# Order of first-layer and second-layer products in the expert steps of an audio tower on one core

### What does this kernel compute?

```python
h = _L0_tok_ref(x, ...)                       # 8 x 375 x 256
h = h + _L0_attn_ref(_layernorm(h), ...)      # projections, convolution, scan, projection
h = h + _L0_ffn_ref(_layernorm(h), ...)
...
# in _L0_ffn_ref: E, H = 8, 1024
probs = jax.nn.sigmoid(x_flat @ Wg + bg)
weights = probs * (probs > THRESHOLD)
h = jax.nn.relu(jnp.einsum('td,edh->eth', x_flat, W1) + b1[:, None, :])
expert_out = jnp.einsum('eth,ehd->etd', h, W2) + b2[:, None, :]
combined = jnp.einsum('te,etd->td', weights, expert_out)
```

### Which lines change?

In each step the second-layer products are issued ahead of the step's first-layer product, and no longer behind it. The chores stay in front of both. The waits, the buffers, the number of matmuls and the programs of the other engines stay as they are.

```diff
                         chore(b, t)
                         if more:
                             chore_ahead(b + 1, t)
+                    seconds(f, s, old)
                     first(f, par, s)
-                    seconds(f, s, old)
                 release()
```

### What did one profiled run look like?

One profiled execution on the slowest core, in us unless ns is written; L12 is line 12 of the kernel. 1 busy time (PEld: TensorE's weight loads), 2 busy tenths in 40 slices (PEclk: granted clock), 3 DMA queues, 4 the chain that ended last, 5 costly groups with the idle time before them and its releaser, 6 DMA issues.

```text
span 1411.8 us, 27299 instructions
## 1 busy us (share of the span) xinstructions
PE 1209.2 (86%) x8444; PEld 874.9 (62%) x8444; DVE 1108.3 (79%) x1996; ACT 1092.8 (77%) x2019; POOL 1106.0 (78%) x1072
## 2 busy tenths in 40 slices
PE   6113245999999999999999999999999999999997
PEld 4012123676767676667677776767676776777775
DVE  3889959898899889997989799988999899920000
ACT  2878655788878888788888887888878888966675
POOL 1587674898789878987889779987898889975554
PEclk8555556999999999999999999999999999999999
DMA  8384523434243424442543334342444244400000
GB/s 263 103 253 148 164 54 100 110 92 96 71 118 100 98 67 118 107 99 52 125 117 88 78 91 123 91 101 63 119 103 93 57 107 109 104 2 12 1 1 12
DMA packets 98998, 134.55 MB, mean 95 GB/s; under 512 B 9700, under 2 KB 96167, under 8 KB 98846
## 3 DMA queue, kind: packets, MB, share of 16 engines
q1 hardware_dynamic: 92286, 122.23, 34.4%
q10 hardware_dynamic: 6560, 10.49, 2.3%
HBM read 128.84 MB, written 3.84 MB: 94 GB/s over the span
## 4 chain that ended last, share of the span: by engine, by line
PE 37%; issue 21%; POOL 21%; ACT 5%; DVE 4%; DMA 1%; POOLq 1%; ACTq 0%; DVEq 0%
PE O L568 16%; PE Z L554 16%; POOL y L1265 8%; POOL fa L1277 7%; POOL fa L1288 4%; PE C L403 2%; DVE hs L1111 1%; ACT fa L782 1%; DVE V L1101 1%; ACT decay L761 1%; PE C L420 1%; PE C L470 1%; DMA brow<-bc_kept 1%; ACT fa L780 1%; POOL w_lo L1315 1%
## 5 line engine op out<-in xcount | busy, mean ns | idle before, releaser
L568 PE MATMUL O<-w_hi,fa 128*128 128x256 f16 x3072 | 577.7, 273 | 19.4 <-POOL fa L1277 19.3
L1277 POOL TENSOR_TENSOR fa<-fa 128x375 f16<-128x375 f32 x512 | 448.7, 888 | 141.8 <-ACT fa L782 140.4
L1101 DVE TENSOR_TENSOR_SCAN V<-decay,V 128x375 f32<-128x375 f32 x512 | 476.7, 931 | 42.5 <-ACT decay L761 42.3
L1265 POOL TENSOR_TENSOR y<-y,hs 128x750 f32<-128x750 f32 x256 | 422.2, 1649 | 102.6 <-DVE hs L1111 102.3
L780 ACT ACTIVATE fa<-Z,hb_s,zs 128x375 f32<-128x375 f32 x512 | 345.0, 674 | 126.5 <-PE Z L554 126.0
L568 PE MATMUL O<-w_lo,fa 128*128 128x256 f16 x1536 | 419.3, 273 | 0.0
L568 PEld LDWEIGHTS O<-w_hi,fa 128*128 128x128 f16 x3072 | 301.1, 98 | 93.5 <-POOL fa L1277 33.1
L782 ACT ACTIVATE fa<-Z,hb_s,zs 128x375 f16<-128x375 f32 x512 | 345.7, 675 | 2.2 <-PE O L568 2.2
L761 ACT ACTIVATE decay<-dl,chan_s 128x374 f32<-128x374 f32 x512 | 285.0, 616 | 10.8 <-DVE V L1101 10.3
L1095 DVE TENSOR_TENSOR V<-brow,V 128x375 f32<-128x375 f32 x512 | 268.9, 525 | 15.5 <-DMA brow<-bc_kept 15.1
L1111 DVE TENSOR_TENSOR hs<-crow,V 128x375 f32<-128x375 f32 x512 | 273.5, 534 | 3.8 <-DMA crow<-bc_kept 3.5
(11 more groups left out here) (161 smaller groups left out, 978.7 us busy)
## 6 DMA issues: line engine op xcount, KB each, us to landing
brow<-bc_kept SPq DMA_DIRECT2D x256, 187.5 KB, 3.1
crow<-bc_kept SPq DMA_DIRECT2D x256, 187.5 KB, 3.1
x_tok<-in_x SPq DMA_DIRECT2D x42, 125.0 KB
xu<-in_x_t SPq DMA_DIRECT2D x21, 250.0 KB, 3.5
fa<-in_w ACTq DMA_DIRECT2D x4, 1024.0 KB, 6.4
w_hi<-in_w ACTq DMA_DIRECT2D x3, 1024.0 KB, 7.3
w_lo<-in_w ACTq DMA_DIRECT2D x3, 1024.0 KB, 11.0
out<-fa SPq DMA_DIRECT2D x8, 375.0 KB
```

The costliest lines, as they stand in the source:

```text
L568: last = mm(O[:, b, cols], hp[hq][:, s % HR, t * P:t * P + 128], w2p[wp][:, e, j, :], start=(j == 0 and n == 0 and t != 1), stop=(j == HJ ...
L1101: v.tensor_tensor_scan(drv[:, h, :], decay[:, n % DR, h, :], drv[:, h, :], 0.0, ALU.mult, ALU.add).then_inc(S["scan_done"], 1)
L1265: g.tensor_tensor(y[:, :, :], y[:, :, :], hs[:, n % SL, :, :], ALU.add).then_inc(S["y_added"], 1)
L1277: g.tensor_tensor(hp[1][:, s % HR, 0:T], h32[:, s % HR, :], hp[0][:, s % HR, 0:T], ALU.subtract).then_inc(S["lo_done"], 1)
```

### How fast was the old version?

| what | value |
|---|---|
| median of the timed runs | 1412.09 us |
| profiled execution, its own time | 1413.6 us |
| its span | 1411.8 us |
| TensorE matmul busy (PE) | 1209.2 us, 86% |
| weight load busy (PEld) | 874.9 us, 62% |
| VectorE busy (DVE) | 1108.3 us, 79% |
| ScalarE busy (ACT) | 1092.8 us, 77% |
| GpSimd busy (POOL) | 1106.0 us, 78% |

### What happened to the run time?

Run time went up by 4.9%.

The changed kernel takes 1481.91 us (median of 4 runs, 1480.19 to 1482.59) against 1412.25 us for the kernel before in the same session: 69.7 us slower, ratio 1.0487 with a 95% interval of 1.0475 to 1.0499. The prediction had the direction right and the size wrong by a factor of 2.3 (1570 us, range 1515 to 1620).

What follows compares the result with a forecast made beforehand. The prediction took TensorE to bound the kernel; 1412 us plus 125 us of waits for the emptied accumulator plus 34 us for GpSimd's subtraction made 1571 us, predicted as 1570 us, range 1515 to 1620.

Steps and rivals of the forecast that it cites:

- That TensorE bounds the kernel and nothing is removed: Where the change acts, TensorE is busy 145.0 of 150 us; the counts of first-layer and second-layer groups stay.
- That the emptying is triggered by the first-layer product: At a new expert, ScalarE empties the accumulator after that step's activations; 0.97 us of TensorE work covers it, before 2.9.
- The price of that wait where the scan runs: At each new expert's first second-layer product, 2.0 us of waiting for the emptied accumulator, 56 times, with ScalarE late.
- The second term: TensorE's second-layer products wait longer for GpSimd's subtraction: 0.6 us per expert net, 34 us in all.
- TensorE has no idle time that could absorb either: On TensorE, neither the accumulator waits (125 us) nor the subtraction waits (34 us) can be absorbed by idle time.
- The first term: Waits of new experts' first second-layer products for the emptied accumulator: 56 times 2.0 and 8 times 1.6, 125 us.
- The rival: ScalarE and GpSimd mostly run ahead, so only existing idle time and chore waits are shuffled: 1405 us; chance of faster 0.03.

### Why the direction was right and the size was not

The words first: in each of an expert's eight steps TensorE forms a first-layer product, ScalarE applies two activations to it, GpSimd subtracts the two, and three steps later TensorE adds the second-layer product to the expert's accumulator, which ScalarE empties between two experts. Chores are TensorE's work for other parts of the model between the steps. A gap is the time from one matmul's start to the next beyond the usual distance.

The main cause of the 70 us (1412.3 to 1481.9 us) is the wait of each expert's first second-layer product for the emptied accumulator. In the changed kernel the gaps ahead of these 64 products are 83.3 us, before they were 2.7. With ScalarE emptying the accumulator ahead of that step's activations, and TensorE in the changed order, the time fell from 1481.9 to 1430.5 us. With TensorE in the old order and only this wait brought in, by emptying one step later, the kernel took 1484.8 us, of which a few us may be a lower clock.

- **That TensorE bounds the kernel and nothing is removed: right.** Its busy time is 1212.4 us after and 1209.2 before, and the added gaps (66.9 us) are the added stretch (67.6 us).
- **That the emptying is triggered by the first-layer product that the change puts behind the old expert's last second-layer product, and that 0.97 us of work is left to cover it: right.** In the last batch, without the scan, a wait of 1.6 us was forecast. The gaps there are 12.6 us for 8 experts, 1.57 each. In the kernel before, the same product started 0.39 us after the emptying had ended and did not wait for it.
- **The price of that wait where the scan runs, 2.0 us for each of 56 experts: the first step that failed.** The gaps are 1.25 us on average. Two things were mis-sized. ScalarE was taken to be late by 0.4 us more than in the quiet stretch, but the emptying ends 2.62 us after the trigger in the changed kernel, against 2.5 us in the quiet stretch. (In the kernel before it ends 2.80 us after, and also with the order of before and the emptying one step later; that TensorE's wait lets ScalarE catch up is therefore not shown.) And the chores that TensorE has in those two steps were left out: the waiting product starts 2.72 us after the trigger, of which 0.97 is the first-layer product and 1.25 the gap, so 0.50 us is chores. The forecast for all 64 was 125 us, the gaps are 83, which is 81 more than before.
- **The second term, 34 us more of waits for GpSimd's subtraction, since TensorE has less work of its own between a first-layer product and the second-layer product that uses it: the place right, the sum wrong.** The forecast put the waits behind GpSimd's three additions for an expert. There, ahead of an expert's sixth product, the gaps rose from about 8.5 to 21 us; ahead of the others they fell. In all, the gaps ahead of second-layer products other than the first rose by 5.5 us only, from 22.8 to 28.3. With the accumulator emptied early they were 46.2 us, and with the wait alone in the old order 2.7: GpSimd catches up while TensorE stands at the accumulator. With the changed order in five steps of eight, none of them around the emptying, these gaps were 42.0 us and the kernel took 1426.9 us, 14 us over before; 11.7 us of its gaps stand where its two orders meet, so the lead's own price stays open.
- **"TensorE has no idle time that could absorb either": wrong.** Before, the expert steps held 59.4 us of gaps. Those ahead of the first layer and the chores shrank from 29.3 to 10.5 us. They were 10.7 us with the accumulator emptied early and 14.3 us with the wait alone in the old order, so either part of the change shrinks them; by what mechanism was not isolated. With the 5.5 us more ahead of the second-layer products, everything but the accumulator's gaps gave 14 us back, where 34 more had been forecast, a difference of 48 us. The first term was 44 us too large (125 less 81). The two make 92 us, against an error of the time of 89 us; the gap count catches 67 of the 70 us.
- **The rival, that the other engines run so far ahead that nothing is lost (1405 us): false**, since the emptying waits in ScalarE's own program for a first-layer product that TensorE has only just formed. Gaps ahead of the first layer and the chores did shrink as it says, by 19 us, but far from enough.

The costs don't add. The wait in the old order costs 72 us, the changed order with no wait at the accumulator 14, the change 70. With the accumulator emptied early 18 us are left. The gaps at the subtraction grew by more than that, but whether the short lead or the activations, which now stand behind the emptying, made them grow was not settled. With the second layer four steps behind as well, the kernel still took 1428.9 us: the waits on the subtraction halved, and others appeared ahead of the chores (2 to 20 us) and the first layer (8.5 to 16.5 us). At four steps the four buffers of the activations also run out: ScalarE waited 12.0 us in all for TensorE to free one. Whether this holds up the first layer, and why the chores wait more, stays open.

### What carries over to other kernels?

When two groups of work on one engine swap places, look for the rare point where a buffer turns over, and ask what the other engine's program puts ahead of the instruction that frees it: here an emptying of 1.20 us stood behind two activations, and the swap took 1.9 us of work from between trigger and use. The Trainium skill's page "Perfetto Trace Analysis", section "Optimization Strategy", says that the same gap repeating on the engine that should be full can mean too little on-chip memory for the next tile. This trace has such a gap (a wait on line 791 of 1.3 us on average, 56 times), and it is a wait for the one accumulator to come free; a second accumulator was not tried. The order alone brought the gap, and with the emptying ahead of the activations it fell from 72.8 to 6.9 us in all. To price such a wait, take the slack at its use point in several stretches, the engine's own chores included, and count what the wait gives back: GpSimd, which was nearly late, caught up in it here, and the waits on it shrank from 22.8 to 2.7 us with the wait alone.

### What was not expected of the hardware?

In the changed kernel the granted clock did not react to the gaps. TensorE was busy 145.0 of 150 us before and 138.6 after, and the clock stood at 1.00 (2.4 GHz) between 850 and 1000 us in both. From 250 us to the end of its work no gap of the changed kernel is over 1.93 us, and no stretch there has the lower level. In the front part, where TensorE is busy 67 of the first 220 us, the mean granted clock is 0.58 in the changed kernel.

Longer waits were another matter. With the order of before and the emptying one step later, the gaps reach 2.8 us and the clock fell to 0.50 (1.2 GHz) for five short stretches, four of them just behind a gap of 2.2 to 2.8 us at the accumulator and one behind a gap of 2.8 us ahead of a first-layer product. The kernel before has one such stretch, behind its one gap of 2.86 us. The windows and TensorE's timeline of the kernel that empties one step later:

```profile
850.00:1000.00 150.00, 137.43 (x973) 99.79 (x972) 132.49 (x236) 117.29 (x226) 122.79 (x119) 0.98 0.38 97
...
822.00:825.00 3.00, 3.00 (x12) 2.05 (x10) 0.00 (x0) 0.62 (x1) 2.63 (x5) 0.50 0.33 100
...
820.76 0.28 PE L568 MATMUL O<-w_hi,fa 128*128 128x256 f16 x1 [2.65 <-ACT fa L791]
...
823.01 0.42 PE L568 MATMUL O<-w_lo,fa 128*128 128x256 f16 x1
```

The product behind the wait begins at full speed (0.28 us a matmul) and ends at 0.42 us. Not every gap of that length was followed by a fall: there are others of 2.0 to 2.8 us in this kernel with the clock at 1.00 behind them.
